# Expert rows scattered in four batches beside the second pass, instead of all at once behind it

## The diff under test

The rows are placed and scattered in four batches of 8, 7, 6 and 4 groups. Each expert fills pages of 128 places; a batch goes on in the page that the one before left open, and new pages follow all earlier ones, so that a batch can be placed once its own rows are counted. A page's expert is worked out at the end, from the pages that each batch ended with. ScalarE copies the logits out of PSUM, which VectorE did, and TensorE waits for ScalarE alone; the row moments are computed for a batch at once. The unread products come in sixteens at four places: ahead of the last two batches' prefix products, behind them, and behind the turning of the page's experts. In `sum_segments` the zeroing is cut into slices between the groups, and the router's weights are prepared between the first products.

```diff
-WARM = 3
-LAST = 16
+WARM = 16
...
                     pe.wait_ge(xt_ready, i + 1)
-                    if i == 0:
-                        pe.wait_ge(rw_ready, 1)
-                    else:
+                    pe.wait_ge(rw_ready, 1)
+                    if i:
...
                         i = block_at(g)
+                        if g == 1 and m == K - 1:
+                            router_turned()
+                        if g == 3 and m == 0:
+                            router_summed()
                         if i is not None and m == 1:
                             turn(i)
...
+                def clear(g):
+
+                    lo, hi = (min((j * K + 2) * 128, NR) if j else 0 for j in (g, g + 1))
+                    if lo < hi:
+                        for c in range(KD):
+                            nc.vector.memset(acc[:, c, lo:hi], 0.0)
+                        dve.drain()
+
                 nc.vector.memset(ONEM[:, :], 1.0).then_inc(ones_set, 1)
-                nc.vector.memset(ACC[:, :], 0.0)
-                nc.vector.tensor_copy(RWI[:, 0, 0:128], ident[:, :])
-                nc.vector.tensor_copy(RWI[:, 1, NE:NE + 128], ident[:, :])
-                dve.wait_ge(rw_T, 1)
-                nc.vector.tensor_copy(RWT[:, :, :], pL[:, 0:KD * NE].rearrange("p (c e) -> p c e", e=NE)).then_inc(rw_copied, 1)
-                dve.drain()
-                dve.wait_ge(rw_sums, 1)
-                for c in range(KD):
-                    last = nc.vector.scalar_tensor_tensor(RWC[c], pL[:, 128:128 + NE], -1.0 / D, RWT[:, c, :], ALU.mult, ALU.add)
-                last.then_inc(rw_ready, 1)
+                clear(0)
+
...
+                    clear(g + 1)
+                    if g == 1:
+                        router_weights()
+                    if g == 2:
+                        router_centred()
...
-    CH = 5
+    ends = [0, 8, 15, 21, NGR]
+    LATE = 5
+    NQ = len(ends) - 1
+    BIG = 12582912.0
     FULL = RB * 128 / N
     ZC = ACC[:, :].rearrange("p (c n) -> p c n", c=KD)
 
     def blocks_of(q):
-        return slice(q * CH * GT, min((q + 1) * CH * GT, RB))
+        return slice(ends[q] * GT, min(ends[q + 1] * GT, RB))
...
+                pool.wait_ge(ids_kept, 1)
+                for q in range(NQ):
+                    o = blocks_of(q)
+                    pool.wait_ge(rs_ready, q + 1)
+                    nc.gpsimd.tensor_copy(XP[:, o, D], MV[:, o, 0])
+                    nc.gpsimd.tensor_copy(XP[:, o, D + 1], RSTD[:, o]).then_inc(pay_ready, 1)
+                    pool.wait_ge(pos_ready, q + 1)
+                    pool.wait_ge(pay_ready, q + 1)
+                    pool.drain()
+                    for i in range(blocks_of(q).start, blocks_of(q).stop):
+                        pool.indirect_dma_start(SORTD[:, :], bass.IndirectOffsetOnAxis(ap=POSI[:, i:i + 1], axis=0),
+                                                GX[:, i * PW:(i + 1) * PW], None, bounds_check=TL * 128 - 1, oob_is_err=False
+                                                ).then_inc(put, 16)
...
-                        last = nc.scalar.activation(GX[:, i * PW:i * PW + D].rearrange("p (c q) -> p c q", c=KD), rows_psum(i),
-                                                    ACT.Copy)
+                        nc.scalar.activation(GX[:, i * PW:i * PW + D].rearrange("p (c q) -> p c q", c=KD), rows_psum(i), ACT.Copy)
+                        last = nc.scalar.activation(LG[:, i, :], pZ[i % (2 * GT)][:, 128:128 + NE], ACT.Copy)
                     last.then_inc(x_kept, 1)
 
                 def roots(q):
                     o = blocks_of(q)
-                    act.wait_ge(v_ready, min((q + 1) * CH, NGR))
+                    act.wait_ge(v_ready, q + 1)
...
-                roots(NGR // CH - 1)
-                act.wait_ge(rs_ready, NGR // CH)
-                nc.scalar.activation(XP[:, :, D], MV[:, :, 0], ACT.Copy)
-                nc.scalar.activation(XP[:, :, D + 1], RSTD[:, 0:RB], ACT.Copy)
-                nc.scalar.activation(XP[:, :, PW - 1], IDF[:, :], ACT.Copy).then_inc(pay_ready, 1)
+                    for q in range(NQ - 1):
+                        if g == ends[q + 1]:
+                            roots(q)
+                roots(NQ - 1)
 
...
+                def prefix(q):
+
+                    pe.wait_ge(cnt_ready, q + 1)
+                    nc.tensor.matmul(pC[:, 0:NE], below[:, :], CNT[:, :], start=True, stop=True)
+                    nc.tensor.matmul(pC[:, NE:2 * NE], ONEM[:, :], CNT[:, :], start=True, stop=True).then_inc(pre_ready, 1)
+
                 for g in range(NGR):
                     pe.wait_ge(zr_ready, g + 1)
                     if g >= 2:
-                        pe.wait_ge(l_read, g - 1)
+                        pe.wait_ge(x_kept, g - 1)
...
-                pe.wait_ge(cnt_ready, 1)
-                nc.tensor.matmul(pC[:, 0:NE], below[:, :], CNT[:, :], start=True, stop=True)
-                nc.tensor.matmul(pC[:, NE:2 * NE], ONEM[:, :], CNT[:, :], start=True, stop=True).then_inc(pre_ready, 1)
-                for i in range(RB // 2, RB + 1):
-                    pe.wait_ge(sent, i)
-                    for k in range(WARM if i < RB else LAST):
-                        nc.tensor.matmul(bank[4][:, 0:D], ident[:, :], GX[:, 0:D], start=True, stop=True)
+                    for q in range(NQ - 1):
+                        if g == ends[q + 1] + LATE:
+                            prefix(q)
+
+                def unread():
+
+                    for k in range(WARM):
+                        nc.tensor.matmul(bank[2 * GT][:, 0:D], ident[:, :], zr[0][:, :, 0:128], start=True, stop=True)
+
+                for q in range(NQ):
+                    if ends[q + 1] + LATE >= NGR:
+                        unread()
+                        prefix(q)
+                unread()
+                pe.wait_ge(te_ready, 1)
+                nc.tensor.matmul(pC[0:1, 128:256], TEC[:, :], ident[:, :], start=True, stop=True).then_inc(te_psum, 1)
+                unread()
...
+                def moments(q):
+
+                    o = blocks_of(q)
+                    half, gap, spread, square = (v[:, o] for v in (MHALF, MGAP, MSUM, MGSQ))
...
+                    nc.vector.scalar_tensor_tensor(MV[:, o, 1], spread, 1.0 / D, square, ALU.mult, ALU.add).then_inc(v_ready, 1)
...
+                    nc.vector.tensor_tensor(hot.rearrange("p e i -> p i e"), v, best, ALU.is_equal)
+                    dve.drain()
+                    if q == 0:
+                        dve.wait_ge(id_set, 2 + 2 * len(FIRST))
+                    nc.vector.tensor_tensor_scan(CUMF[:, 0:NE * nb], FIRST[nb][:, :], HOTF[:, 0:NE * nb], 0.0, ALU.mult, ALU.add)
+                    dve.drain()
+                    nc.vector.tensor_copy(CNT[:, :], cum[:, :, nb - 1]).then_inc(cnt_ready, 1)
+
+                def place(q):
+
+                    o, nb = blocks_of(q), size(q)
+                    hot, cum, u, lt = (v[:, 0:NE * nb].rearrange("p (e i) -> p e i", i=nb) for v in (HOTF, CUMF, UF, LTF))
+
+                    def wide(v):
+                        return v[:, :].unsqueeze(2).to_broadcast([128, NE, nb])
+
...
+                    dve.wait_ge(pre_ready, q + 1)
+                    nc.vector.tensor_tensor(c1[:, :], c0[:, :], pC[:, NE:2 * NE], ALU.add)
+                    nc.vector.scalar_tensor_tensor(EX[:, :], pC[:, 0:NE], -1.0, c0[:, :], ALU.add, ALU.add)
...
+                    nc.vector.tensor_tensor(lt, cum, wide(LE), ALU.is_lt)
+                    dve.drain()
+                    nc.vector.tensor_tensor(u, cum, wide(EB), ALU.add)
...
+                    nc.vector.tensor_reduce(POSF[:, o], u.rearrange("p e i -> p i e"), AX.X, ALU.add)
+                    dve.drain()
+                    nc.vector.tensor_tensor(POSI[:, o], POSF[:, o], SKIPF[:, o], ALU.add).then_inc(pos_ready, 1)
+
+                def experts_of_tiles():
+
+                    for q in range(NQ):
...
+                    nc.vector.tensor_scalar(TEC[:, :], TEC[:, :], float(NE - 1), None, ALU.min).then_inc(te_ready, 1)
+                    dve.wait_ge(te_psum, 1)
+                    nc.vector.tensor_copy(TE0[:, :], pC[0:1, 128:128 + TL])
+                    nc.vector.tensor_scalar(TE1[:, :], pC[0:1, 128:128 + TL], float(EH), None, ALU.mult)
+                    nc.vector.tensor_scalar(TE2[:, :], pC[0:1, 128:128 + TL], float(D), None, ALU.mult)
+
...
                     dve.wait_ge(x_kept, g + 1)
                     for i in blocks:
-                        last = nc.vector.tensor_copy(LG[:, i, :], pZ[i % (2 * GT)][:, 128:128 + NE])
-                    last.then_inc(l_read, 1)
-                    for i in blocks:
                         row_stats(nc, ST, GX, i, PW)
...
-                    if g > CH and g % CH == 1:
-                        choose(g // CH - 1)
-                choose(NGR // CH - 1)
...
+                    for q in range(NQ):
+                        if g == ends[q + 1] - 1:
+                            moments(q)
```

(178 more changed lines are left out.)

24 lines of the change are left out of this document (removed).

## The program it belongs to

```python
def _L1_gnn_ref(features, src, dst, W_src, gamma, beta):      # 6250 nodes, 100000 edges, dst sorted
    msgs = (features @ W_src)[src]
    sums = segment_sum(msgs, dst, n)
    x = sums / maximum(deg, 1.0) + features
    x = (x - mean(x, 0)) * rsqrt(var(x, 0) + BN_EPS) * gamma + beta
    return relu(x)

def _L1_ffn_ref(x, router_w, router_b, W1, b1, W2, b2):       # 32 experts, 256 -> 64 -> 256
    idx = argmax(x @ router_w.T + router_b, axis=-1)
    h = relu(x @ W1[idx] + b1[idx])
    return relu(h @ W2[idx] + b2[idx])

x = x + _L1_gnn_ref(_layernorm(x), src, dst, ...)
x = x + _L1_ffn_ref(_layernorm(x), ...)
```

## Where the time went without the edit

| what | us |
|---|---|
| median of 3 runs (lowest to highest) | 3069.9 (3067.18 to 3076.92) |
| time of the profiled execution | 2978.19 |
| its span | 2976.6 |
| busy: TensorE, VectorE, ScalarE, GpSimd | 2259.3, 1727.2, 1325.7, 1851.7 |
| aggregation of the third layer, first gather to last product | about 1616 to 2613 |
| first and second pass, positions, scatters | about 2617 to 2842 |
| expert tiles | about 2842 to 2976 |

### Its profile

The page is one execution under the profiler, slowest core; times in us unless marked ns, Lnnn a source line. Parts: engine busy times, 40 slices in busy tenths (PEclk is TensorE's granted clock), DMA queues, the critical chain, the costliest instruction groups (busy, mean ns, idle before and its releaser), DMA issues. The chain is left out here.

```text
span 2976.6 us, 47473 instructions
## 1 busy us (share of the span) xinstructions
PE 2259.3 (76%) x12308; PEld 1915.6 (64%) x12308; DVE 1727.2 (58%) x5652; ACT 1325.7 (45%) x4721; POOL 1851.7 (62%) x1935
## 2 busy tenths in 40 slices
PE   5987576766666666699993788887877777788588
PEld 4887566666566655578882666666666666678455
DVE  6533888888888888677763333333333333365345
ACT  1533555555555445455553333333333343355045
POOL 5575777777777777431114777777777777700555
PEclk8999788888888788799996766667667776789799
DMA  7699444444444445340001333333333333300453
GB/s 212 173 230 238 107 112 112 111 111 113 112 113 113 112 112 132 118 141 15 22 22 44 105 106 106 106 105 106 105 106 105 106 105 107 105 10 12 118 151 96
DMA packets 252036, 322.64 MB, mean 108 GB/s; under 512 B 154771, under 2 KB 183049, under 8 KB 251383
## 3 DMA queue, kind: packets, MB, share of 16 engines
q0 software_dynamic: 89424, 235.59, 27.7%
q1 hardware_dynamic: 157704, 81.01, 11.5%
q10 hardware_dynamic: 4640, 3.02, 0.5%
HBM read 275.36 MB, written 48.24 MB: 109 GB/s over the span
## 5 line engine op out<-in xcount | busy, mean ns | idle before, releaser
L1520 POOL DMA_INDIRECT Gb<-normed_rows,SRCT x784 | 754.1, 962 | 248.9 <-issue 223.9
L1567 PE MATMUL pAb<-HOTb,Gb 128*128 128x128 f32 x3136 | 757.5, 392 | 195.6 <-DMA Gb<-normed_rows,SRCT 178.2
L1567 PEld LDWEIGHTS pAb<-HOTb,Gb 128*128 128x128 f32 x3136 | 601.9, 273 | 342.1 <-issue 165.5
L1637 DVE TENSOR_TENSOR ACC<-ACC,pAb 128x256 f32 x784 | 330.7, 422 | 639.5 <-PE pAb L1567 569.6
L1102 POOL DMA_INDIRECT GX<-ft_rows,SRCT x432 | 412.4, 955 | 131.4 <-issue 127.2
L1188 ACT ACTIVATE ACC<-apA 128x254 f32 x784 | 301.0, 384 | 407.7 <-PE apA L1261 333.3
L1261 PE MATMUL apA<-AHOT,GX 128*128 128x129 f32 x1920 | 304.9, 328 | 83.5 <-DVE GX L1410 83.3
L1261 PEld LDWEIGHTS apA<-AHOT,GX 128*128 128x128 f32 x1920 | 290.4, 241 | 102.1 <-DVE GX L1410 102.0
L1599 ACT ACTIVATE HOTb<-OFFb 128x1024 f32<-128x1024 f32 x98 | 103.6, 1057 | 510.0 <-PE pAb L1567 509.9
L1102 POOL DMA_INDIRECT G<-ft_rows,SRCT x288 | 275.1, 955 | 87.6 <-issue 84.8
L1594 ACT ACTIVATE OFFb<-iota,NRELb 128x128 f32<-128x128 f32 x784 | 239.7, 388 | 6.7
(11 more groups left out here) (418 smaller groups left out, 4069.4 us busy)
## 6 DMA issues: line engine op xcount, KB each, us to landing
ebuf<-in_edge_attr_dram SPq DMA_DIRECT2D x49, 448.0 KB
Gb<-normed_rows,SRCT POOLq DMA_INDIRECT x784, 2.7
rows_by_expert<-ffn_PADT SPq DMA_DIRECT2D x1, 10360.0 KB, 45.7
sT<-rows_by_expert SPq DMA_DIRECT2D x80, 129.5 KB, 2.3
GX<-ft_rows,SRCT POOLq DMA_INDIRECT x480
ft_rows<-row SPq DMA_DIRECT2D x25, 231.0 KB
GX<-in_x_dram SPq DMA_DIRECT2D x10, 560.0 KB
G<-ft_rows,SRCT POOLq DMA_INDIRECT x304
```

Of the source, the lines that this page charges most:

```text
L1520: pool.indirect_dma_start(G[g % R][m][:, :], None, TABLE[:, :], bass.IndirectOffsetOnAxis(ap=SRCT[:, t:t + 1], axis=0)).then_inc(g_in[g % ...
L1567: last = nc.tensor.matmul(pA[q % NBK][:, o:o + EP], G[k][m][:, c * 128:(c + 1) * 128], HOT[g % 2][:, m, :], start=True, stop=True)
L1637: last = nc.vector.tensor_tensor(acc[:, :, ds(b, EP)], acc[:, :, ds(b, EP)], pA[q % NBK][:, o:o + KD * EP].rearrange("p (c r) -> p c r", c ...
```

## A guess before measuring

The prediction took the 87 us between the last layer's second pass and the expert tiles, GpSimd pacing 63, as what matters; minus 49, minus 2 and minus 5 made minus 56 of 3069.9, hence 3014 us, range 2998 to 3034.

## Measured

Run time went up by 1.4%.

| | median, us | executions, us |
|---|---|---|
| before | 3068.54 | 3063.8 to 3076.9 (8), 2978.2 and 2981.8 (2) |
| changed | 3021.28 | 3016.6 to 3025.9 (10) |

From median to median the changed kernel is 47 us shorter. The ratio of the comparison is 1.0138, 95% interval 1.0121 to 1.0156, that is 1.4% slower: it sets the few short executions of before against those of the changed kernel. The profiled execution of the changed kernel has a span of 3022.1 us, that of before 2976.6.

The account below looks back on a forecast made before the run.

Parts of the forecast that it names:

- Scatters of three batches moved beside the pass: Between last layer's second pass and expert tiles: 42 of 49 blocks scatter early, leaving about 38 us instead of 87, minus 49.
- Placing the last two batches: Behind the last statistics: placing the third batch, choosing and placing the fourth, together about 19 us, perhaps 25 with VectorE late.
- The second pass minus 2: Last layer's second pass: TensorE's waits on VectorE's logits copies go, ScalarE waits at each batch's roots; net minus 2 us.
- the waits for VectorE's copies: In the second pass, TensorE's waits like the 2.3 us one on VectorE's copy of the logits, at four choosings, go.
- The sliced memset minus 5: Head of the aggregation: the sliced memset still holds up gathers piecewise, saving 5 of the 13 us.
- minus 56: Whole kernel: the sum of the terms minus 49, minus 2 and minus 5, taken from 3069.9 us.
- the unread products cost nothing on this path: On the path the prediction summed, the unread products were said to add no time.
- the forecast of faster: Whole kernel: the changed kernel is faster, chance 0.94, against same 0.03 and slower 0.03.
- the way to slower: Pass and tiles: scatters and VectorE operations clash and tiles start on a slow TensorE clock; about 3085 us, slower 0.03.
- a clash of scatters and VectorE: In the pass: scatters and VectorE's small operations shut each other out, adding about 1 us for each of 49 scatters.

## Looking back

### Why the prediction was right about the stage and wrong about the comparison

The main cause of the measured outcome: the change takes about 50 us out of the stages it rewrites, and the executions of the changed kernel ran the expert tiles with TensorE at 1.2 GHz, which costs 90 us against the 2.4 GHz of before's profiled execution (224.8 us for 80 tiles against 134.4). A trace shows it for a further, profiled execution of 3023.6 us; the ten agree with it in time and in the granted clock of the whole span (0.78 to 0.79; executions of before near 2980 us had 0.81). Against executions of before at the same lower level (3064 to 3077 us) the changed kernel's 3021 is faster; against those at the upper level (2978 and 2982) it is slower, and that is the comparison that gives 1.0138. With 20 unread products put right ahead of the first tile in both kernels, all nine executions came out near their kernel's short time, and the change was worth 50.7 us (2990.8 to 2940.1).

The terms, each as the prediction put it and as the two traces show it:

- Scatters of three batches moved beside the pass, leaving 38 us of 87 behind the last statistics, minus 49: measured 44.0, minus 43.4. Right in kind. Placing the last two batches took 21.6 us, as said, but GpSimd still had the third batch to send until about 2784 us, and the last seven scatters started 12 us after their positions were ready.
- The second pass minus 2: measured plus 7.4 (75.8 to 83.2 us). The prediction set the waits for VectorE's copies, which go, against new ones of ScalarE at each batch's square roots. TensorE's waits indeed came out alike: 3.88 and 4.80 us where it had stood four times 2.26. Between its first and last product of the pass it took 2.5 us more, which was not taken apart. The other 4.9 us are an order of work that the sum left out: VectorE chooses and counts the third batch (2744.5 to 2751.2 us) ahead of the last statistics, which now end 6.1 us behind TensorE's last product instead of 1.2.
- The sliced memset minus 5: measured minus 12.8 (991.7 to 978.9 us between first and last gather). The prediction let the slices hold up the gathers piecewise; they do not, and all of the first gather's 13.8 us came back but its own 1.
- Together minus 48.8 against minus 56; the time of 3014 and its range of 2998 to 3034 hold the median of 3021. The pass came out 9 us worse and the memset 8 us better than counted, and these cancelled. And it was luck that the executions of both medians had the same level in the tiles: with the last 16 unread products held back until shortly ahead of the tiles, and no others added, the changed kernel once had the upper level and took 2926.3 us, 72 below the range.

The step that failed lies outside the sum. The prediction left the tiles as they were and said, without a reason, that the unread products cost nothing on this path; so the tiles' part of the change stood at nothing, where 224.8 us were measured against 134.4. It took its rows from an execution of 2978 us and subtracted their sum from a median of 3070 without asking what the 92 us between them were. They are the level of the clock in the tiles: before without its unread products, in an execution of 3068 us, showed 0.50 there (before itself has no trace of that time). So there were two kernels to compare with, and the forecast of faster needed a word on which level the changed kernel would have. A slow clock in the tiles stood only in the sentence on the way to slower, where the 3085 us leave it about 22 (3085 less 3014 and 49), not 90, beside a clash of scatters and VectorE that did not happen (scatters beside the pass took 0.97 to 1.43 us, one per 1.28 to 1.7).

Not the cause: the pages. With the last 16 unread products held back, the same pages ran at 0.97 in one execution (2926.3 us); three others took 3025 to 3031. And without pages, in before without unread products, the tiles ran at 0.50. Nor does the number of unread products alone settle it: with 36 instead of 16 at the end, and a rest of 3.6 us behind them, all four executions took 3024 to 3029 us; with none, one took 3031.5.

Open: what decides the level when there is a rest. Before had the upper one in 2 of 10, 0 of 7 and 6 of 8 timed executions on three occasions, with 12.8 us of rest in its one trace; without unread products 1 of 4; the changed kernel 0 of 10, with 12.1 us. The second and third occasions were on two different chips, and for the first no chip is recorded, so the chip may have a part in it. Whether the change itself made the upper level rarer is not settled by these counts. Nor is it settled that products right ahead of the first tile ensure it, since their nine executions ran beside a before that had it in 6 of 8.

### What to carry to other kernels

Where a profiled execution and the timed ones differ by per cents, find the stage that differs ahead of any sum: a gain of 50 us is read wrongly across two levels that lie 90 us apart. If work is to keep TensorE's clock up, put it in TensorE's own order directly ahead of the first instruction that needs it: nine of nine executions built so were at the upper level, though not all of that need be its doing, while a rest of 3.6 us lost it in one trace and one of 2.9 us kept it in another. Scatters that wait for one long chain of counts can be sent in batches behind the arithmetic, until the arithmetic's own engine holds up the pass.

### What the runs showed of the hardware

A busy TensorE can stay at 1.2 GHz: in the changed kernel 80 tiles took 210 us with no idle time that the profile shows behind the first instruction, and a granted clock of 0.50 from the first to the last, while in before's profiled execution of the same instructions it rose within 5 us of the first. The Trainium skill, "TensorE: Matmul & The Clock Gate", Part 1, says that how busy the engine has been recently sets the clock and that a busy one is given 2.4 GHz; the unread products here agree (in the traces of six kernels, runs of them begun at 0.50 ended at 1.00), the changed kernel's tiles do not.

One VectorE memset of 10.69 us went with a GpSimd gather of 13.82 us beside it; cut into slices of 0.9 to 1.1 us, it went with gathers of 0.94 to 0.99. What in the long one holds the gather up was not tried.
